# Who empties the bank of y sums: VectorE's copy and add moved to ScalarE and TensorE

## The diff under test

ScalarE copies the bank out, after decay 11 of the following run (for the last run of an image, after the loop), as `f`, its activation call. Forward runs go to `YS`; backward runs go straight to `XS`, since TensorE starts their sum with `YS` through the identity, as a 17th term.

```diff
 # ScalarE
+                    def y_run(r):
+                        at = piece_at(r)
+                        act.wait_ge(y_added.sem, y_added.at(b, (r + 1) * NSTATE))
+                        dst = XS[r // 6][:, at:at + PC] if r // 3 % 2 else u(YS + at, PC)
+                        f(dst, two_banks(Y_BANK), ACT.Copy).then_inc(y_out.sem, 1)
...
                             for n in range(block_no * BLOCK, (block_no + 1) * BLOCK):
                                 part(n)
+                            if r >= 1 and block_no == 2 and part == decay:
+                                y_run(r - 1)
...
+                y_run(RUNS - 1)
                 act.wait_ge(y_out.sem, y_out.at(b))
 # TensorE, add_y
+                    other = r // 3 % 2 == 1
+                    if n == 0 and other:
+                        at = piece_at(r)
+                        for c0, cw in PC_CUTS:
+                            mm(PS[:, Y_BANK + c0 // 512, 0:cw], ident, u(YS + at + c0, cw), start=True, stop=False,
+                               skip_group_check=True)
                     for c0, cw in PC_CUTS:
                         last = mm(PS[:, Y_BANK + c0 // 512, 0:cw], ident,
-                                  ring(A, t)[:, c0:c0 + cw], start=(n == 0), stop=(n == NSTATE - 1),
+                                  ring(A, t)[:, c0:c0 + cw], start=(n == 0 and not other), stop=(n == NSTATE - 1),
                                   skip_group_check=True)
 # VectorE
-                def y_run(r):
-                    at = piece_at(r)
-                    dve.wait_ge(y_added.sem, y_added.at(b, (r + 1) * NSTATE))
-                    if r // 3 % 2 == 0:
-                        v.tensor_copy(u(YS + at, PC), two_banks(Y_BANK)).then_inc(y_out.sem, 1)
-                    else:
-                        dve.wait_ge(y_out.sem, y_out.at(b, 3 * (r // 3)))
-                        v.tensor_tensor(XS[r // 6][:, at:at + PC], u(YS + at, PC), two_banks(Y_BANK), ALU.add)\
-                            .then_inc(y_out.sem, 1)
...
-                        if n == Y_AT and r >= 1:
-                            y_run(r - 1)
...
-                y_run(RUNS - 1)
```

## The program it belongs to

```python
h = phi * jnp.cumsum(dbx / (phi + 1e-12), axis=3)
y = jnp.einsum('bkdln,bknl->bkdl', h, c) + Ds[None, :, :, None]
y1 = y[:, 0]
y2 = y[:, 1, :, ::-1]
...
ys = (y1 + y2 + y3 + y4).reshape(Bs, E, Hs, Ws)
```

## Baseline

| what | value |
|---|---|
| median time | 5653.98 us |
| the profiled execution's own time | 5637.09 us |
| its span | 5635.3 us |
| busy over the span: VectorE, GpSimd, TensorE, ScalarE | 4635.3, 3869.0, 3916.7, 3475.3 us |
| busy from 600 to 1000 us (scan stage): VectorE, GpSimd, ScalarE, TensorE | 395.55, 364.64, 291.94, 267.71 us |
| VectorE copies out of the bank (L1181) | 36, median 947 ns |
| VectorE adds out of the bank (L1184) | 36, median 945 ns |
| TensorE waits for those copies, for those adds (L936) | 46.9, 41.6 us |

### Profiler output for the unedited kernel

One profiled execution on the slowest core, in us unless ns is written; L12 is line 12 of the kernel. 1 busy time (PEld: TensorE's weight loads), 2 busy tenths in 40 slices (PEclk: granted clock), 3 DMA queues, 4 the chain that ended last, 5 costly groups with the idle time before them and its releaser, 6 DMA issues.

```text
span 5635.3 us, 52661 instructions
## 1 busy us (share of the span) xinstructions
PE 3916.7 (70%) x12696; PEld 1865.5 (33%) x12696; DVE 4635.3 (82%) x3901; ACT 3475.3 (62%) x3784; POOL 3869.0 (69%) x2948
## 2 busy tenths in 40 slices
PE   7766666667876666666787666666678766666667
PEld 4322222224532222222453222222245322222324
DVE  4599999984459999998445999999844599999984
ACT  4577777742457777774245777777424577777742
POOL 2299989870229998987022999898702399989870
PEclk9898989899789898989978989898997898989899
DMA  0122212110012112211001212221100121212210
GB/s 23 44 65 65 65 62 68 62 45 9 7 44 68 62 65 65 65 62 45 9 7 44 68 62 65 64 66 62 45 13 4 47 65 62 67 63 65 65 42 7
DMA packets 108686, 279.09 MB, mean 50 GB/s; under 512 B 21892, under 2 KB 21892, under 8 KB 107236
## 3 DMA queue, kind: packets, MB, share of 16 engines
q1 hardware_dynamic: 107908, 271.91, 15.8%
q10 hardware_dynamic: 448, 3.54, 0.2%
HBM read 262.39 MB, written 5.90 MB: 48 GB/s over the span
## 4 chain that ended last, share of the span: by engine, by line
DVE 34%; issue 31%; PE 28%; ACT 4%; POOL 2%; DVEq 1%; DMA 0%; ACTq 0%; POOLq 0%; SPq 0%
PE psum L746 14%; DVE work L1210 14%; DVE psum L1196 9%; PE psum L936 5%; DVE work L1157 3%; DVE work L1172 2%; PE psum L809 2%; DVE work L1220 1%; POOL work L456 1%; PE psum L918 1%; PE psum L793 1%; PE psum L901 1%; PE psum L880 1%; PE psum L828 1%; PE psum L873 1%
## 5 line engine op out<-in xcount | busy, mean ns | idle before, releaser
L456 POOL TENSOR_TENSOR work<-work 128x768 f32<-128x768 f32 x1152 | 2149.7, 1872 | 55.6 <-ACT work L665 55.6
L936 PE MATMUL psum<-work,packed_weights 128*128 128x512 f32 (+1 forms) x4608 | 1922.6, 545 | 94.1 <-DVE work L1181 46.9
L918 PE MATMUL psum<-b_c_split_rows,state_selectors 96*128 96x512 bf16 x3312 | 896.2, 356 | 1327.0 <-DVE work L1210 1253.7
L656 ACT ACTIVATE work<-work,neg_a 128x768 f32<-128x768 f32 x1152 | 1026.0, 930 | 1016.2 <-PE psum L936 1013.0
L1210 DVE TENSOR_TENSOR_SCAN work<-work,small,psum 128x768 f32<-128x768 f32 x768 | 1388.4, 1808 | 43.2 <-DVE psum L1196 1.9
L475 POOL TENSOR_TENSOR work<-work,c_rows_spread 128x768 f32<-128x768 f32 x648 | 1176.5, 1816 | 117.2 <-DVE work L1210 113.8
L936 PEld LDWEIGHTS psum<-work,packed_weights 128*128 128x128 f32 x4608 | 883.0, 213 | 929.1 <-issue 814.6
L1196 DVE TENSOR_TENSOR psum<-work,psum 128x768 f32<-128x768 f32 x1152 | 1083.5, 941 | 45.1 <-POOL work L456 38.8
L665 ACT ACTIVATE work<-work,small,neg_a 128x768 f32<-128x768 f32 x1152 | 1077.6, 1017 | 6.0 <-POOL small L469 2.3
L918 PEld LDWEIGHTS psum<-b_c_split_rows,state_selectors 96*128 96x128 bf16 x3312 | 222.7, 102 | 1947.1 <-DVE work L1210 1688.2
L1210 DVE TENSOR_TENSOR_SCAN work<-work,psum 128x768 f32<-128x768 f32 x384 | 671.1, 1748 | 7.5 <-ACT work L656 1.8
(11 more groups left out here) (140 smaller groups left out, 3741.6 us busy)
## 6 DMA issues: line engine op xcount, KB each, us to landing
c_rows_spread<-c_rows SPq DMA_DIRECT2D x1296, 192.0 KB, 3.3
b_c_split_rows<-work SPq DMA_DIRECT2D x48, 144.0 KB, 3.6
scan_input<-in_x SPq DMA_DIRECT2D x4, 864.0 KB, 6.4
out<-work ACTq DMA_DIRECT2D x4, 864.0 KB, 4.9
c_rows<-dt_and_c_rows SPq DMA_DIRECT2D x4, 576.0 KB, 5.0
work<-in_xpw SPq DMA_DIRECT2D x4, 258.0 KB, 2.7
packed_weights<-in_pack SPq DMA_DIRECT2D x1, 979.5 KB
b_c_split_rows<-in_masks SPq DMA_DIRECT2D x4, 236.2 KB
```

Source lines behind the costliest of these rows:

```text
L456: nc.gpsimd.tensor_tensor(ring(G, t), ring(G, t), u(UX[r % 2], PC), ALU.mult)\
L656: f(ring(A, t), u(DL[r % 2], PC), ACT.Exp, scale=NA[:, k:k + 1]).then_inc(a_ready.sem, 1)
L918: last = mm(PS[:, bank + c0 // 512, 0:cw], spread, PBC[:, 2 * which + s, at + c0:at + c0 + cw], start=True, stop=True)
L936: last = mm(PS[:, Y_BANK + c0 // 512, 0:cw], ident, ring(A, t)[:, c0:c0 + cw], start=(n == 0), stop=(n == NSTATE - 1), skip_group_check=True)
```

## Forecast, written ahead of the run

VectorE was taken to bound the scan stage. Net losses of 53 us an image in runs 1 to 16, less about 1 gained in run 17, made 208 us over four images: 5862 us, range 5790 to 5920.

## Measured

Change in run time: +3.4%.

The changed kernel takes 5839.3 us (median of four runs, 5831.51 to 5867.72) against 5653.7 us for the kernel before: 1.0343 times as long, 95% interval 1.031 to 1.0376. That is some 186 us slower; the forecast was 5862 us, range 5790 to 5920. The profiled execution took 5867.72 us, 28 us more than the median, so its rows are used for single waits and sums of rows, not for the total. In it VectorE's first multiply by b began at 275.9 us, in the profiled execution before at 247.1 us: these 29 us lie ahead of the first scan stage, where the change touches nothing.

The account below looks back on a forecast made before the run.

Parts of the forecast that it names:

- VectorE bounds the scan stage: Scan stage: 1152 scans, 2059.5 us of VectorE work, stood idle only 50.7 us in all before they began.
- ScalarE reaches the end of decay 11 too late, and its chain after decay 7 holds no wait that could shrink: ScalarE's stream: decay 11 ends near 770.0, the copy near 770.9; VectorE multiplies by b at 773.1 instead of 770.16.
- The rival: ScalarE catches up while VectorE is held, the copy costs no wait, 62 us come off: 5592 us; chance of faster 0.08.
- The loss comes again in each of runs 1 to 16, and not in run 17: Per image, runs 1 to 16 lose 53 us; run 17, with no softplus ahead, gains about 1 us.
- Runs that carry a state lose 0.6 us less: Scans there are 0.06 us longer; over some ten, VectorE arrives 0.6 us later, so the loss is 2.4, not 3.0 us.
- The size of a wait: Net loss per run at VectorE's multiply by b: forward 2.4 or 3.0 us, backward 3.85 or 4.45 us.
- that add takes 1.46 us: TensorE's first add of a run, behind the copy: 1.46 us, then the b row of piece 6, 0.50 us.
- 1.46 us was forecast: TensorE's 17th term: backward runs pay 1.46 us more for it.
- The saving for each copy or add taken off VectorE, 0.87 us: 72 copies and adds leave VectorE, about 0.87 us each from start to next start, some 62 us.

## Review

### Why the prediction was right

The main cause is the place of the copy in ScalarE's stream. Put after decay 11 (ScalarE's Exp for piece 11), the copy came when TensorE had already stood idle for it, 180.2 us in all before the first adds of runs and 188.8 us before the 17th terms; TensorE works in program order, so the next spread of b was late and VectorE, which bounds the scan stage, waited 351.8 us where it had waited 5.5 us. With the copy alone moved some 7 us up, ahead of the Ln of the softplus, and everything else of the change kept, those waits were 18.5 us and the kernel took 5615.2 us, 0.9937 of the kernel before, instead of 5839.3. PSUM — Partial Sum Buffer in the Trainium skill (section Engine vs sequencer instructions) has it that ScalarE's and VectorE's queues are strictly first in, first out, and that TensorE's matmuls keep program order; the trace agrees: in one backward run the spread of b that VectorE wanted came behind 6.05 us of idle time, the 17th term and the first add.

Step by step:

- *VectorE bounds the scan stage.* It did: taking the 72 copies and adds off it, with the copy on time, made the kernel 36 us faster (5651.2 to 5615.2).
- *ScalarE reaches the end of decay 11 too late, and its chain after decay 7 holds no wait that could shrink.* It did. From decay 7 to the end of decay 11 the kernel before was forecast at 19.4 us (750.64 to about 770.0); in the changed kernel one such stretch took 19.35 us (802.95 to 822.30) without a gap. The rival, that ScalarE would catch up, did not come about.
- *The loss comes again in each of runs 1 to 16, and not in run 17.* It did: each of the four images shows 16 waits of over 3 us, one in each of these runs.
- *Runs that carry a state lose 0.6 us less.* About so: in the first image forward runs that carry one waited 4.24 to 4.31 us (run 1: 3.29), those that carry none 4.88 and 4.96 us; backward runs 5.47 to 6.87 against 6.62 to 7.17 us.
- *The size of a wait was set too low.* The forecast net losses, with the saved 0.87 us put back, make waits of 53 + 16 x 0.87 = 67 us an image; the first image had 86.2 us. The step that failed is "that add takes 1.46 us", said of the first add of a run into the bank. It was read from the wrong row: in the kernel before, the add of 1.46 us at 768.00 is the second of its run, and the first, at 766.09, took 1.53 us. In other runs of the same trace the first add was far longer:

```profile
433.33 2.90 PE L936 MATMUL psum<-work,packed_weights 128*128 128x512 f32 x4 [1.30 <-DVE work L1181]
...
766.09 1.53 PE L936 MATMUL psum<-work,packed_weights 128*128 128x512 f32 x4 [1.30 <-DVE work L1181]
```

  Of its 68 first adds that waited 1.30 us for VectorE, 25 took 1.53 us and 43 took 1.88 to 2.90 us. The granted clock goes with the length; why it was 0.50 behind some of these waits and 1.00 behind others of the same 1.30 us is open. The windows (columns: stretch, length, busy time and count of TensorE, its weight loads, VectorE, ScalarE and GpSimd, granted clock, DMA share, GB/s), first of the kernel before around these two adds, then of the changed kernel around a wait of 6.05 us that ended at 823.14:

```profile
431.00:432.00 1.00, 0.47 (x2) 0.12 (x2) 1.00 (x2) 0.99 (x2) 1.00 (x3) 1.00 0.01 3
433.30:436.00 2.70, 2.67 (x4) 1.33 (x5) 2.67 (x3) 2.69 (x4) 2.70 (x2) 0.50 0.03 6
766.10:767.60 1.50, 1.50 (x4) 0.63 (x4) 1.50 (x2) 1.49 (x3) 1.50 (x1) 1.00 0.00 0
```

```profile
805.00:816.00 11.00, 7.55 (x27) 3.07 (x25) 10.93 (x10) 10.92 (x12) 10.32 (x8) 1.00 0.22 73
820.00:821.00 1.00, 0.00 (x0) 0.00 (x0) 0.97 (x2) 1.00 (x2) 1.00 (x2) 0.73 0.00 0
822.90:825.90 3.00, 2.76 (x5) 1.58 (x6) 0.00 (x0) 0.10 (x1) 3.00 (x4) 0.50 0.22 81
```

  In the changed kernel the grant fell during the wait from 1.00 to 0.50, the 1.2 GHz level, and what came first behind the wait, an add or a 17th term, took 2.90 us in each of runs 1 to 16 of the first image. So the work behind the wait took twice the forecast time, and backward runs paid that for the 17th term and for part of the add behind it: with the 17th term taken out, the waits fell by 92.0 us, 2.9 us for each of 32 backward runs, where 1.46 us was forecast. A slow add alone was not the loss: with the 17th term added to the kernel before and VectorE still emptying the bank, the larger matmul of the term took 1023 ns on average, much as in the changed kernel (1072 ns), and the time, 5655.8 us, could not be told from the 5651.2 us of the kernel before. With ScalarE's copy moved up, TensorE did not wait at all before the term, and that matmul took 593 ns.

```profile
L950 PE MATMUL psum<-work,packed_weights 128*128 128x512 f32 x72 | 69.9, 1072 | 188.8 <-ACT scan_input L656 116.2 <-ACT work L656 72.6
```

- *The saving for each copy or add taken off VectorE, 0.87 us, was set too high.* Across the copy, from the multiply by b to the next scan, the kernel before took 1.72 us (764.14 to 765.86). Without it the changed kernel took 0.97 us (816.45 to 817.42), so 0.75 us was saved, and 0.65 us in runs that carry a state (1.71 against 1.06 us): some 46 us in the scan stages, not 62.
- *A gain was left out of the sum.* The forecast took the rest of VectorE's work as fixed. But the softplus step next to piece 5 (L1157 before, L1174 after), whose two inputs both lie in SBUF, took 107 us less, as it now comes just after the wait, when GpSimd has run out of work:

```profile
L1157 DVE SCALAR_TENSOR_TENSOR work<-work 128x768 f32<-128x768 f32 x72 | 187.2, 2600 | 0.0
```

```profile
L1174 DVE SCALAR_TENSOR_TENSOR work<-work 128x768 f32<-128x768 f32 x72 | 79.9, 1110 | 0.0
```

The larger waits (86.2 against 67 us an image, so about 77 us over four) and the smaller saving (16 us) nearly cancel against the shorter softplus step (107 us). That the total came within 23 us is to that extent luck: the path was right, two of its sizes and a missing term were not. The rows of the two profiled executions add up as follows. The four scan stages, from the first to the last multiply by b of each image, took 3986.9 us before and 4188.1 us after, 201 us more: 346 us of waits, less 107 us of softplus and 46 us of copies and adds, and 8 us that these rows do not assign. The other 29 us between these two executions lie ahead of the first scan stage: there the grant was 0.50 from 50 to 100 us in the changed kernel's execution and 0.83 in the other; why is open. Between the medians lie 186 us.

### What to carry to other kernels

When work moves to an engine with idle time, look up when that engine reaches the new place, not how much it idles: here ScalarE idled over 1000 us before its decays, but from decay 7 to the end of decay 11 it had no pause in any run, and after decay 11 the copy began about 5 us after TensorE had run out of other work (822.21 against 817.09 us in one backward run). A buffer's release belongs at the first place in the engine's stream that comes after the buffer's last writer is done; the same instructions 7 us earlier turned 3.4% slower into 0.6% faster. And price what stands behind a new wait from rows that stand behind a wait: here 2.90 us for the first add, not 1.46.

### What the runs showed that was not expected

A VectorE instruction with two SBUF inputs can lose to several GpSimd instructions in a row. The timelines of the kernel with the copy ahead of the Ln, GpSimd first, then VectorE:

```profile
832.11 1.82 POOL L475 TENSOR_TENSOR work<-work,c_rows_spread 128x768 f32<-128x768 f32 x1
833.90 1.79 POOL L456 TENSOR_TENSOR work<-work 128x768 f32<-128x768 f32 x1
835.64 0.17 POOL L469 COPY small<-work 128x1 f32<-128x1 f32 x1
835.78 1.79 POOL L456 TENSOR_TENSOR work<-work 128x768 f32<-128x768 f32 x1
840.28 0.18 POOL L469 COPY small<-work 128x1 f32<-128x1 f32 x1 [2.71 <-DVE work L1215]
```

```profile
833.42 4.97 DVE L1174 SCALAR_TENSOR_TENSOR work<-work 128x768 f32<-128x768 f32 x1
```

The softplus step is booked from 833.42 to 838.39, 0.82 us after GpSimd's last multiply ended at 837.57 and GpSimd ran dry. In the changed kernel the same instruction met an idle GpSimd (no instruction from 827.34 to 832.97) and took 0.95 us. SBUF — State Buffer in the Trainium skill (section Who interferes with whom) states that a VectorE instruction with two SBUF inputs contends with a GpSimd instruction that reads SBUF; by its section Summary: rules for kernel authors the second to issue blocks until the first finishes. The trace agrees that it blocks; it differs in how long, since here the wait went on through the GpSimd instructions queued behind the first one. By kernel the 72 steps took 79.9 us (late copy), 187.2 us (kernel before) and 218.5 us (copy on time). With the copy on time the step thus gives 31 us back (187.2 to 218.5) of the 46 us or so that the change takes off VectorE in the scan stages. What is left, 15 us, is near the 18 us by which these two profiled executions differ (5637.1 and 5618.9 us); the medians differ by 36 us. That the overlap sets the length is read from these rows; no run took GpSimd's work away to test it.
